# Attention with half of its weight blocks made by transposing DMAs, and the next stage's weights loaded from ScalarE's queue

## What was changed

Only the steps whose key block lies in or after the query tile's own are computed: 144 of the 256. In 112 of these, called far, the key block lies beyond the tile, and the two float16 halves (128 x 1024) of the weight are turned by a DMA that transposes, from SyncE's queue; three matmuls per turned block (`mirror`) give the share of the values that the left-out block would have given. The sums of the left-out blocks are the sums of the far weights along the keys: GpSimd adds the float32 weights of two steps at a time into `below_sum` (56 additions of 128 x 1024), and small matmuls with a column of means (`column`) reduce them across partitions. The outputs of a tile now come from several parts and are added by VectorE in `raw`. The split halves have five slots in place of four. The loads of the expert weights go to ScalarE's queue, one after every eighth exponential.

```diff
--- before.py
+++ after.py
@@ -1656,119 +1656,235 @@
 
 
     KEYS = TOK // CH
-    STEPS = TPB * KEYS
     BLOCKS = TILE // CH
     DIAG = TILE - CH
-    SLOTS = 4
+    steps = [(i, m) for i in range(TPB) for m in range(BLOCKS * i, KEYS)]
+    far = [g for g, (i, m) in enumerate(steps) if m // BLOCKS > i]
+    pairs = [(i, j) for i in range(TPB) for j in range(i + 1, TPB)]
+    STEPS = len(steps)
     SCORES, AHEAD = 4, 3
+    SLOTS, SPLITS, TURNED = 4, 5, 3
+    ITEM_LAG, ADD_LAG, EVICT_LAG, COLUMN_LAG, TAKE_LAG = 4, 2, 3, 4, 6
+
+    def last(i):
+        return steps.index((i, KEYS - 1))
+
+    def is_far(g):
+        return steps[g][1] // BLOCKS > steps[g][0]
+
+    def turns(g):
+        return 16 * sum(is_far(e) for e in range(g % SPLITS, g + 1, SPLITS))
+
+    def sums_to(g):
+        return far.index(g) // 2 + 1
+
+    item_at, step = [], -1
+    for n in range(len(pairs)):
+        for c in range(BLOCKS):
+            step = max(step + 1, far[BLOCKS * n + BLOCKS - 1] + ITEM_LAG)
+            item_at.append(step)
+
     with Part(nc, "at") as part:
         weight = part.sb("weight", [CH, SLOTS, TILE])
-        w_high = part.sb("w_high", [CH, SLOTS, TILE], F16)
-        w_low = part.sb("w_low", [CH, SLOTS, TILE], F16)
-        row_sum = [part.sb(f"row_sum{e}", [CH, TPB, KEYS]) for e in range(2)]
+        split = part.sb("split", [CH, SPLITS, 2, TILE], F16)
+        mirrored = part.sb("mirrored", [CH, TURNED, 2 * BLOCKS, TILE], F16)
+        below_sum = part.sb("below_sum", [CH, 2, TILE])
+        row_sum = part.sb("row_sum", [CH, TPB + 1, KEYS])
         total = part.sb("total", [CH, KEYS])
         score_ps = [part.ps(f"score_ps{k}", [CH, TILE]) for k in range(SCORES)]
         out_ps = [part.ps(f"out_ps{k}", [CH, TILE]) for k in range(2)]
+        mirror_ps = [part.ps(f"mirror_ps{k}", [CH, TILE]) for k in range(2)]
         strip, never, below = masks.strip, masks.never, masks.below
-        (scores_done, exp_done, w_split, w_done, values_done, evicted, total_done, share_done) = part.sems(
-            "scores_done exp_done w_split w_done values_done evicted total_done share_done")
+        (scores_done, exp_done, w_split, w_done, values_done, mirror_done, mirror_added, evicted, cleared, below_added,
+         column_done, column_taken, total_done, share_done) = part.sems(
+            "scores_done exp_done w_split w_done values_done mirror_done mirror_added evicted cleared below_added "
+            "column_done column_taken total_done share_done")
+        turned = [part.sem(f"turned{k}") for k in range(SPLITS)]
 
         with nc.Block() as block:
             @block.sync
             def _(sp):
 
                 weights.load_small(nc, sp)
-                for m in range(weights.EARLY):
-                    weights.load(sp, m)
+                for f, g in enumerate(far):
+                    i, m = steps[g]
+                    n, k = divmod(f, BLOCKS)
+                    sp.wait_ge(w_done, g + 1)
+                    if k == 0 and n >= TURNED:
+                        sp.wait_ge(mirror_done, n - TURNED + 1)
+                    sp.dma_start_transpose(mirrored[:, n % TURNED, :, chunk(k, CH)],
+                                           split[:, g % SPLITS, :, :].rearrange("p h q -> p (h q)")
+                                           ).then_inc(turned[g % SPLITS], 16)
                 clear_ended(sp)
 
             @block.tensor
             def _(pe):
                 def scores(g):
 
-                    b, i, m = g // STEPS, g // KEYS % TPB, g % KEYS
+                    i, m = steps[g]
...
                 def values(g):
 
-                    b, c, m = g // STEPS, g // KEYS, g % KEYS
+                    i, m = steps[g]
                     pe.wait_ge(w_split, g + 1)
-                    if m == 0 and c >= 2:
-                        pe.wait_ge(evicted, c - 1)
-                    nc.tensor.matmul(out_ps[c % 2][:], v_high[:, m, :], w_high[:, g % SLOTS, :],
-                                     start=(m == 0), stop=False)
-                    nc.tensor.matmul(out_ps[c % 2][:], v_low[:, m, :], w_high[:, g % SLOTS, :],
+                    if m == BLOCKS * i and i >= 2:
+                        pe.wait_ge(evicted, i - 1)
+                        pe.wait_ge(column_taken, i - 1)
+                    nc.tensor.matmul(out_ps[i % 2][:], v_high[:, m, :], split[:, g % SPLITS, 0, :],
+                                     start=(m == BLOCKS * i), stop=False)
+                    nc.tensor.matmul(out_ps[i % 2][:], v_low[:, m, :], split[:, g % SPLITS, 0, :],
                                      start=False, stop=False)
                     pe.wait_ge(w_done, g + 1)
-                    nc.tensor.matmul(out_ps[c % 2][:], v_high[:, m, :], w_low[:, g % SLOTS, :],
+                    nc.tensor.matmul(out_ps[i % 2][:], v_high[:, m, :], split[:, g % SPLITS, 1, :],
                                      start=False, stop=(m == KEYS - 1)).then_inc(values_done, 1)
+
+                def mirror(n, c):
+
+                    i, j = pairs[n]
+                    m = BLOCKS * i + c
+                    if c == 0:
+                        if n >= 2:
+                            pe.wait_ge(mirror_added, n - 1)
+                        for g in far[BLOCKS * n:BLOCKS * (n + 1)]:
+                            pe.wait_ge(turned[g % SPLITS], turns(g))
+                    high, low = mirrored[:, n % TURNED, c, :], mirrored[:, n % TURNED, BLOCKS + c, :]
+                    nc.tensor.matmul(mirror_ps[n % 2][:], v_high[:, m, :], high, start=(c == 0), stop=False)
+                    nc.tensor.matmul(mirror_ps[n % 2][:], v_low[:, m, :], high, start=False, stop=False)
+                    last_one = nc.tensor.matmul(mirror_ps[n % 2][:], v_high[:, m, :], low,
+                                                start=False, stop=(c == BLOCKS - 1))
+                    if c == BLOCKS - 1:
+                        last_one.then_inc(mirror_done, 1)
+
+                def column(i):
+
+                    pe.wait_ge(below_added, sums_to(last(i)))
+                    pe.wait_ge(evicted, i + 1)
+                    for k in range(BLOCKS):
+                        for h in range(2):
+                            last_one = nc.tensor.matmul(out_ps[i % 2][:, k:k + 1], below_sum[:, h, chunk(k, CH)],
+                                                        const.mean[:, 0:1], start=(h == 0), stop=(h == 1))
+                    last_one.then_inc(column_done, 1)
 
                 for g in range(AHEAD):
                     scores(g)
-                for g in range(BATCH * STEPS):
-                    b, i, m = g // STEPS, g // KEYS % TPB, g % KEYS
-                    if g + AHEAD < BATCH * STEPS:
+                for g in range(max(STEPS, item_at[-1] + 1)):
+                    if g + AHEAD < STEPS:
                         scores(g + AHEAD)
-                    values(g)
+                    if g < STEPS:
+                        values(g)
+                    if g in item_at:
+                        mirror(*divmod(item_at.index(g), BLOCKS))
+                    for i in range(TPB - 1):
+                        if g == last(i) + COLUMN_LAG:
+                            column(i)
 
             @block.scalar
             def _(act):
-                for g in range(BATCH * STEPS):
-                    b, i, m = g // STEPS, g // KEYS % TPB, g % KEYS
-                    if g % STEPS == 0 and b >= 2:
-                        act.wait_ge(total_done, b - 1)
+                act.wait_ge(cleared, 1)
+                for g, (i, m) in enumerate(steps):
                     act.wait_ge(scores_done, g + 1)
                     if g >= SLOTS:
                         act.wait_ge(w_done, g - SLOTS + 1)
+                        if is_far(g - SLOTS):
+                            act.wait_ge(below_added, sums_to(g - SLOTS))
                     nc.scalar.activation(weight[:, g % SLOTS, :], score_ps[g % SCORES][:], ACT.Exp,
-                                         bias=below[:, 0:1], scale=1.0 / math.sqrt(CH), accum_out=row_sum[b % 2][:, i, m:m + 1]
+                                         bias=below[:, 0:1], scale=1.0 / math.sqrt(CH), accum_out=row_sum[:, i, m:m + 1]
                                          ).then_inc(exp_done, 1)
+                    if g % 8 == 0 and g // 8 < weights.EARLY:
+                        weights.load(act, g // 8)
 
             @block.vector
             def _(dve):
                 def split_weight(g):
                     dve.wait_ge(exp_done, g + 1)
-                    if g >= SLOTS:
-                        dve.wait_ge(values_done, g - SLOTS + 1)
-                    nc.vector.tensor_copy(w_high[:, g % SLOTS, :], weight[:, g % SLOTS, :]).then_inc(w_split, 1)
+                    if g >= SPLITS:
+                        dve.wait_ge(values_done, g - SPLITS + 1)
+                        if is_far(g - SPLITS):
+                            dve.wait_ge(turned[g % SPLITS], turns(g - SPLITS))
```

(105 more changed lines are left out.)

## What the kernel has to compute

```python
def _L2_attn_ref(q):
    scale = 1.0 / np.sqrt(HIDDEN_SIZE).astype(np.float32)
    sim = jnp.einsum('blh,bmh->blm', q, q) * scale
    diag = jnp.eye(L, dtype=bool)
    sim = jnp.where(diag[None, :, :], jnp.float32(-1000000000.0), sim)
    attn = jax.nn.softmax(sim, axis=-1)
    return jnp.einsum('blm,bmh->blh', attn, q)
...
    t = t + _L2_attn_ref(_ln_t(t))
    t = t + _L2_ffn_ref(_ln_t(t), L2_ffn_gate_w, L2_ffn_gate_b, L2_ffn_weight1, L2_ffn_weight2)
```

## Where the time went without the edit

| what | us |
| --- | --- |
| median of 3 runs | 2037.95 |
| the profiled execution, its own time | 2038.09 |
| its span, slowest core (core 5) | 2036.4 |
| attention, first exponential to last (core 5) | 1031.8 to 1367.8 |
| last matmul of attention starts | 1370.02 |
| next stage: its transfers share 0.82 of the DMA engines from | 1420 to 1480 |

### Its profile

How to read it: one execution, slowest core, us unless ns; L and a number is a source line. 1 busy time by engine, 2 the same in 40 slices (tenths; PEclk the granted TensorE clock), 3 DMA queues, 4 the chain that set the end, 5 groups by cost and what they waited for, 6 DMA issues and landing times. The chain is left out here.

```text
span 2036.4 us, 23781 instructions; the slowest of 8 cores (2023.1 to 2036.4 us)
## 1 busy us (share of the span) xinstructions
PE 1798.7 (88%) x7006; PEld 828.9 (41%) x7006; DVE 1578.1 (77%) x2159; ACT 1236.2 (61%) x2370; POOL 1162.9 (57%) x815
## 2 busy tenths in 40 slices
PE   8888888888989898879889999997987888888778
PEld 3333333333333333323344444443554555555344
DVE  4899999999999999976688888886114777777341
ACT  4667777776777676533355555554016989989510
POOL 1699999999999999966710000002101566666310
PEclk8899999999999999999899999998997989989889
DMA  2444444444444444410060000001753324233064
GB/s 59 167 162 167 167 162 161 157 164 167 167 166 167 162 163 157 162 45 1 1 212 20 1 1 1 1 1 49 245 161 85 97 84 135 84 106 81 1 211 142
DMA packets 87822, 225.91 MB, mean 111 GB/s; under 512 B 16678, under 2 KB 43022, under 8 KB 69262
## 3 DMA queue, kind: packets, MB, share of 16 engines
q1 hardware_dynamic: 86170, 224.38, 33.1%
q10 hardware_dynamic: 1524, 0.02, 0.0%
HBM read 222.15 MB, written 2.23 MB: 110 GB/s over the span
## 5 line engine op out<-in xcount | busy, mean ns | idle before, releaser
L1172 DVE TENSOR_TENSOR_SCAN m_state<-m_fade_ps,m_carried,m_driven 128x512 f32<-128x512 f32 x512 | 620.2, 1261 | 11.8 <-ACT m_fade_ps L1077 11.1
L1254 POOL TENSOR_TENSOR m_seen<-m_state,m_c_wide 128x1024 f32<-128x1024 f32 x254 | 593.5, 2362 | 15.3 <-DVE m_state L1172 14.6
L951 PE MATMUL m_y_ps<-m_seen,k_ident 128*128 128x512 f32 x1024 | 488.5, 604 | 35.5 <-POOL m_seen L1254 35.5
L1077 ACT ACTIVATE m_fade_ps<-m_dt,m_decay 128x512 f32<-128x512 f32 x512 | 349.1, 689 | 224.4 <-DVE m_state L1172 223.3
L951 PEld LDWEIGHTS m_y_ps<-m_seen,k_ident 128*128 128x128 f32 x1024 | 187.4, 190 | 313.4 <-issue 209.1
L1735 ACT ACTIVATE at_weight<-at_score_ps,aq_below 128x512 f32<-128x512 f32 x256 | 175.9, 687 | 144.5 <-PE at_score_ps L1696 115.6
L1160 DVE TENSOR_TENSOR m_driven<-m_dtu_ps,m_b_wide 128x1024 f32<-128x1024 f32 x192 | 229.6, 1196 | 0.9 <-DVE m_carried L1186 0.9
L240 POOL TENSOR_TENSOR k_x<-k_x,fr_raw 128x512 f32<-128x512 f32 x8 | 12.4, 1555 | 355.3 <-DVE fr_raw L234 355.3
L1747 DVE TENSOR_TENSOR at_w_low<-at_weight,at_w_high 128x512 f16<-128x512 f32 x256 | 177.3, 692 | 8.8
L1220 POOL TENSOR_TENSOR m_driven<-m_dtu,m_b_wide 128x1024 f32<-128x1024 f32 x64 | 151.2, 2362 | 34.0 <-POOLq L274 34.0
L909 PE MATMUL m_pre_ps<-l_normed,m_wconv_t 128*128 128x512 f32 x240 | 123.4, 610 | 21.8 <-ACT m_u L1013 21.8
(11 more groups left out here) (496 smaller groups left out, 3197.5 us busy)
## 6 DMA issues: line engine op xcount, KB each, us to landing
m_b_wide<-rows_dram SPq DMA_DIRECT2D x64, 1024.0 KB, 7.9
m_c_wide<-rows_dram SPq DMA_DIRECT2D x64, 1024.0 KB, 5.9
f_ring<-in_L_ffn_weight SPq DMA_DIRECT2D x92, 512.0 KB, 12.0
s_wide<-sf_rows SPq DMA_DIRECT2D x8, 1024.0 KB, 6.3
s_wide<-sb_rows SPq DMA_DIRECT2D x8, 1024.0 KB, 6.0
f_ring<-in_L_ffn_weight SPq DMA_DIRECT2D x32, 256.0 KB, 7.7
s_pairs<-sf_rows SPq DMA_DIRECT2D x16, 256.0 KB, 7.4
s_pairs<-sb_rows SPq DMA_DIRECT2D x16, 256.0 KB, 6.8
```

Of the source, the lines that this page charges most:

```text
L951: nc.tensor.matmul(y_ps[h][:], const.ident[:], seen[:, n % AHEAD, h, :], start=False, stop=(n == NS - 1)).then_inc(y_done, 1)
L1077: nc.scalar.activation(ring_bank(q, n, h)[:], dt[q % 2][:, h, :], ACT.Exp, scale=decay[:, h, n:n + 1]).then_inc(fade_done, 1)
L1172: nc.vector.tensor_tensor_scan(state[:, n % AHEAD, h, :], ring_bank(q, n, h)[:], driven[:, s % DRIVES, h, :], carried[q % 2][:, h, n:n + 1 ...
L1254: nc.gpsimd.tensor_tensor(seen[:, n % AHEAD, :, :], state[:, n % AHEAD, :, :], c_wide[g % 2][:, s % ROWS, :].unsqueeze(1).to_broadcast([CH ...
```

## A guess before measuring

Attention was to be bound by VectorE and GpSimd taking turns at SBUF: 269 us for far pairs, 48 us for near steps and a few us more, about 320 us, 18 to 25 us less; kernel 2016 us, range 1988 to 2070 us.

## On the chip

The kernel now needs 1.2% less time.

The changed kernel takes 2016.78 us (median of 4 runs, 2012.29 to 2017.02) beside 2038.59 us for the kernel before on the same chip: a ratio of 0.9877, 95% interval [0.9852, 0.9903], 21.8 us less between the medians. Some executions showed the cores of one die at a lower clock and took longer; they are left out of every comparison, which leaves one execution each, and no interval, for the kernel with GpSimd's additions cut down and for the one with its loads bunched (in their other executions the cores of the die at the usual clock took 1983.9 and 2033.2 us at most).

A forecast was written before the change was run, and what follows sets the result against it.

The forecast's parts named there:

- TensorE was the bound before, and its work falls.: In attention: TensorE is the limit, 1556 matmuls in 337 us; the change leaves 1232 large matmuls, 267 us, 73 us less.
- VectorE and GpSimd exclude each other, and that eats part of the gain.: In attention's far steps: VectorE's weight splits and GpSimd's additions run one after the other, 4.6 us against TensorE's 3.9 us.
- Both read two operands from SBUF: In far steps: VectorE's split (1.12 us) and GpSimd's addition (2.36 us) each read two SBUF operands and so exclude each other.
- The sum, 269 us for 56 pairs of far steps at 4.8 us and 48 us for 32 near steps.: Attention's total: far pairs 269 us with handing-over gaps, near steps 48 us, a few us for the last mirrored tile.
- about 320: Attention's predicted total time in us, from far pairs, near steps and the last mirrored tile.
- The far pairs: Two far steps in attention: 2 x 1.12 + 2.36 = 4.6 us at least, 4.8 us with gaps.
- The near steps: The 32 near steps of attention: 7 matmuls each, 48 us in all.
- 18 to 25 us: Attention's predicted gain: about 320 us, some 18 to 25 us less than before.
- The transposing DMA, the open price.: Far steps: 256 KB per transposing DMA, unpriced; five slots allow about 9 us from split to landing.
- The strongest rival: Each transposing DMA takes 3 us of its queue; far steps 336 us, kernel about 2085 us; slower by over 0.2%: 0.31.
- moving their issue should cost nothing.: Expert weight loads: they have long landed when attention ends, so issuing them elsewhere was claimed to cost nothing.

## Review

### Why the prediction was right, and where its sum was not

The forecast was 2016 us, and 2016.78 us was measured. The agreement to 1 us is luck: the limit was named rightly, but two of its sizes were off in opposite directions. Step by step:

**TensorE was the bound before, and its work falls.** Right. The forecast's 1232 large matmuls at 0.217 us make 267 us; with GpSimd's additions cut to two columns, so that TensorE is the limit nearly throughout, attention took 281.7 us. The forecast left one term out: the small matmuls that reduce the sums across partitions, 16 a tile, take 1.84 us each time, 12.9 us for seven tiles. 267 and 13 make 280.

**VectorE and GpSimd exclude each other, and that eats part of the gain.** Right, and the main cause of the gain's size. The changed kernel's attention took 315.5 us, and 281.7 us with the additions cut down; that kernel took 1983.27 us, 33.5 us less. With additions as large but of other data, that no exponential waits for, the kernel took 2016.89 us, so the cause is GpSimd's work at SBUF and not a buffer that it holds. Of the step "Both read two operands from SBUF" one half was wrong: the cast reads one. It waits all the same (1.98 us in place of 0.42 under an addition).

**The sum, 269 us for 56 pairs of far steps at 4.8 us and 48 us for 32 near steps.** Two sizes were off and cancelled. (A step is far when its key block lies beyond the query tile, and near when it lies in the tile.) From the start of one exponential to the start of the next, ScalarE's timeline gives 241.1 us for the 112 far steps, 4.3 us a pair with most of the small matmuls in it, and 67.9 us for the near ones (31 intervals); 6.5 us from the last exponential to the last large matmul make 315.5 us, the forecast's "about 320".

The far pairs were priced too high. The forecast took 4.6 us as the least that a pair can need, the lengths of two splits and one addition one after the other. But of the 49 intervals between neighbouring starts of GpSimd within a tile 30 are 3.2 to 3.9 us and eight are shorter still, where TensorE needs 3.9 us for the 18 matmuls of a pair; one is 4.6 us, and only ten are 5.3 to 6.3 us. An addition costs VectorE less than its own 2.4 us: the one instruction that it holds up takes about 2 us more (a subtraction 2.72 us in place of 0.69), and two splits with one addition between took 4.15 us (1083.07 to 1087.22 us). Against the kernel with the 49 additions cut down, VectorE's casts and subtractions took 100.1 us more in sum, 2.0 us for each addition. That VectorE falls behind by some tenths a pair, until TensorE's lead of three steps is used up and it waits once for 2 us, fits these intervals; no run tested it.

The near steps were priced too low: seven matmuls are 1.5 us, but the mirrored blocks of the tile before are still being multiplied there (ten matmuls, 2.16 us from one exponential to the next at 1336.54 us), and the forecast had charged them to far steps. The stated gain of "18 to 25 us" was also more than the sum bears out: 337 us before (340 us by its own count of matmuls) less 320 us is 17 to 20 us.

**The transposing DMA, the open price.** The forecast had no price for it and took it to hide in the 9 us that five slots allow. It lands in 3.3 us in the median (10.5 us at most), and no wait for it is seen. The strongest rival, that each takes 3 us of its queue, the far steps go at its pace and the kernel ends at 2085 us, did not come: turning half as much left the time at 2014.77 to 2018.34 us. By the queue's share, 47.8% of 370 us for 112 of them, each takes 1.6 us of the sixteen engines, against about 1.95 us of TensorE per far step (an estimate). The margin is thin: with the additions nearly gone, VectorE waited 32.3 us for transposes.

The Trainium skill, page "DMA: Bandwidth & Descriptors", section "Latency and other measured facts", gives 261 GB/s for one kernel's transposing DMA with a non-contiguous middle dimension; here 29.57 MB in 176.9 us of the engines' time are 167 GB/s, and the measurement decides.

**The expert weights: "moving their issue should cost nothing."** True, and beside the point; this is the step that missed something large. Not to move them costs the whole gain: with the loads put back on SyncE's queue, ahead of the transposes, the kernel took 2039.43 us, a ratio of 1.0004 [0.9993, 1.0016] to the kernel before. The forecast asked only whether the weights would land in time for the next stage, and not what 11.5 MB of them do to a DMA that the step cycle now waits for. Bunched on ScalarE's queue they cost as much (2037.89 us), so the other queue alone does not save the gain; spread over the stage, as in the changed kernel, they did not undo it.

So the measured outcome, 23 us less in attention and 21.8 us less in the kernel, is what TensorE's smaller work gives (57 us, 338.6 to 281.7) less what VectorE and GpSimd take from each other (34 us), provided that the loads keep out of the transposes' way.

### What to carry to other kernels

Giving an idle GpSimd a share of VectorE's data is not free, though no wait names it: look for VectorE instructions whose mean grows while GpSimd is busy, and count both engines' SBUF work as one queue for an upper bound (here 4.6 us a pair, of which 4.15 were needed). Where a step cycle begins to depend on a DMA, a background transfer in the stage can come onto the critical path; spread it by the work's own rhythm, and look at the longest landing as well as the median. When a limit is lifted, write the whole list of the new small operations into the sum, and check its terms one by one afterwards: a forecast can be right by two errors that cancel.

### What the runs showed of the hardware

A DMA issue is not short when the engines are behind: with the loads bunched, one issue held ScalarE for 3.59 us, and on SyncE 22 issues took 29.31 us, 1.33 us each; 11.5 MB in that time would be 390 GB/s, and the trace shows 289 GB/s moved from 1032 to 1061 us, so the issues ran ahead of the data, but not by much (an estimate from these numbers). A transposing DMA of 128x1024 float16 took 1.23 us of SyncE's time to issue and landed 3.3 us later; one of 128x512 took 1.18 us to issue and landed in 2.5 us, so much of both times does not go with the size.

A VectorE cast is stopped by a GpSimd addition and a VectorE copy out of PSUM is not, in the same 3 us of the trace. VectorE's additions with one input in PSUM and one in SBUF are not stopped either: all 21 took 0.68 to 0.69 us, two of them wholly under a GpSimd addition. The stop goes the other way too: the addition that began 0.14 us into a subtraction took 2.76 us, the one that began when only 0.23 us of a cast were left took 2.43.

In the two kernels with crowded loads TensorE's granted clock was 0.77 and 0.74 in the stretch from 1060 to 1100 us, in which it had 98 and 102 matmuls, against 1.00 with 170 in the changed kernel: the waits (one of 24 us with the loads on SyncE's queue, several of up to 5 us with them bunched on ScalarE's) cost some clock besides.
